# A fused perceiver block: loads in small parts, powers in PSUM, four score banks, and a reordered tail

**Profiler page.** How to read it: one execution, slowest core, us unless ns; L and a number is a source line. 1 busy time by engine, 2 the same in 40 slices (tenths; PEclk the granted TensorE clock), 3 DMA queues, 4 the chain that set the end, 5 groups by cost and what they waited for, 6 DMA issues and landing times.

```text
span 313.3 us, 5999 instructions
## 1 busy us (share of the span) xinstructions
PE 293.0 (93%) x1938; PEld 221.2 (71%) x1938; DVE 237.7 (76%) x718; ACT 220.6 (70%) x415; POOL 181.2 (58%) x192
## 2 busy tenths in 40 slices
PE   7799999999989999969999989989999967999996
PEld 7487767777757776636766656667779856979994
DVE  4356986878889988955788598689777557987676
ACT  2716799978858886993978759799966324784642
POOL 3642677877859998794899869745877022000000
PEclk9999999999979999998999999999999999999999
DMA  6999869989869799999999995987999894000000
GB/s 222 408 409 325 152 133 144 188 150 158 171 131 141 139 166 189 199 195 190 171 187 167 202 199 97 178 193 127 155 182 155 222 375 159 1 3 0 2 17 18
DMA packets 143552, 51.84 MB, mean 165 GB/s; under 512 B 136473, under 2 KB 139297, under 8 KB 142753
## 3 DMA queue, kind: packets, MB, share of 16 engines
q1 hardware_dynamic: 143232, 51.20, 78.1%
q10 hardware_dynamic: 288, 0.26, 0.2%
HBM read 17.63 MB, written 0.26 MB: 57 GB/s over the span
## 4 chain that ended last, share of the span: by engine, by line
PE 70%; DVE 11%; DMA 6%; issue 5%; ACT 3%; POOL 3%; SPq 0%; DVEq 0%; ACTq 0%; POOLq 0%
PE ps L1154 8%; PE ps L1182 8%; PE ps L1156 8%; PE ps L1155 7%; PE ps L1183 7%; PE ps L1184 7%; PE ps L874 6%; DMA pT<-p 3%; PE ps L893 3%; PE ps L1107 3%; DVE scores L1465 3%; DMA ctxT_s<-in_ctx_turned_dram 2%; PE ps L1133 2%; ACT sm L540 2%; PE ps L767 1%
## 5 line engine op out<-in xcount | busy, mean ns | idle before, releaser
L1035 POOL TENSOR_TENSOR p<-scores,p 128x512 f16<-128x512 f32 x128 | 150.2, 1196 | 55.1 <-ACT p L1265 54.4
L1465 DVE CUSTOM_DVE_ANT_0 scores<-ps,mask_bias,row_max 128x512 f32<-128x512 f32 x96 | 71.7, 747 | 31.4 <-PE ps L1156 29.9
L1182 PE MATMUL ps<-pT,ctx_hi 128*128 128x256 f16 x256 | 71.1, 278 | 2.9 <-DMA pT<-p 2.9
L1183 PE MATMUL ps<-pT,ctx_hi 128*128 128x256 f16 x256 | 70.7, 276 | 0.0
L1184 PE MATMUL ps<-pT,ctx_lo 128*128 128x256 f16 x256 | 70.5, 275 | 0.0
L1265 ACT ACTIVATE p<-scores 128x1024 f16<-128x1024 f32 x64 | 67.6, 1056 | 2.4 <-DMA pT<-p 0.7
L1154 PE MATMUL ps<-ctxT_hi,qs_hi 128*128 128x512 f32 (+1 forms) x128 | 57.3, 447 | 5.8 <-DVE row_max L1465 4.4
L1258 ACT ACTIVATE scores<-scores,neg_max,q_scale 128x1024 f32<-128x1024 f32 x32 | 39.5, 1233 | 16.6 <-DVE neg_max L1472 16.4
L1156 PE MATMUL ps<-ctxT_hi,qs_lo 128*128 128x512 f32 (+1 forms) x128 | 50.3, 393 | 0.0
L1155 PE MATMUL ps<-ctxT_lo,qs_hi 128*128 128x512 f32 (+1 forms) x128 | 50.1, 391 | 0.0
L1182 PEld LDWEIGHTS ps<-pT,ctx_hi 128*128 128x128 f16 x256 | 25.4, 99 | 24.7 <-issue 15.2
(11 more groups left out here) (188 smaller groups left out, 517.1 us busy)
## 6 DMA issues: line engine op xcount, KB each, us to landing
wq_s<-in_L_xattn_Wq_dram SPq DMA_DIRECT2D x4, 512.0 KB, 9.8
ctxT_s<-in_ctx_turned_dram SPq DMA_DIRECT2D x2, 1024.0 KB, 10.2
ctx_s<-in_ctx_dram SPq DMA_DIRECT2D x2, 1024.0 KB, 12.8
wo_s<-in_L_xattn_Wo_dram SPq DMA_DIRECT2D x2, 1024.0 KB, 15.7
pT<-p SPq DMA_TRANSPOSE x128, 3.4
gu_b<-_L_ffn_gate_up_proj_dram SPq DMA_DIRECT2D x4, 512.0 KB, 6.9
gu_a<-_L_ffn_gate_up_proj_dram SPq DMA_DIRECT2D x3, 512.0 KB, 4.1
down_b__126<-in_L_ffn_down_proj_dram SPq DMA_DIRECT2D x6, 256.0 KB, 8.2
```

Of the source, the lines that this page charges most:

```text
L1035: last = pool.tensor_tensor(p16[:, q, 1, keys], scores[:, q // 2, q % 2 * QUARTER:(q % 2 + 1) * QUARTER][:, keys], p16[:, q, 0, keys], ALU ...
L1182: pe.matmul(u_bank, ch, hi, start=(kb == 0), stop=False)
L1183: pe.matmul(u_bank, ch, lo, start=False, stop=False)
L1465: dve.tensor_tensor_reduce(scores[:, h, keys], bank(i % 2), mask_bias[:, b, keys], 1.0, row_max[:, par, i - 1:i] if i % 4 else -MASKED[b], ...
```

**Old kernel.**

| what | value |
|---|---|
| median of three runs | 314.4 us (312.41 to 315.09) |
| profiled execution | 315.08 us, span 313.3 us |
| TensorE busy | 293.0 us, 93% |
| VectorE busy | 237.7 us, 76% |
| ScalarE busy | 220.6 us, 70% |
| GpSimd busy | 181.2 us, 58% |
| w_qkv load | 768 KB in one issue, 5.7 us to landing |
| gu_a loads | 512 KB in each of three issues, 4.1 us to landing |
| a transpose of p | 3.4 us from issue to landing, 128 of them |

**Task.**

```python
x = x + xattn(layernorm(x), ctx)    # x: 2 x 128 x 256, ctx: 2 x 2048 x 128, 16 heads, 8 kv heads of 128
x = x + attn(layernorm(x))          # 16 heads of 16, unit-normed q and k, rope on even heads, causal
x = x + moe(layernorm(x))           # 8 experts of 256, top 2, all experts computed

def xattn(h, c):
    q, k, v = heads(h @ Wq), heads(c @ Wk), heads(c @ Wv)
    return merge(softmax(q @ k.T / sqrt(128)) @ v) @ Wo
def moe(h):
    gate, up = split(h @ gate_up[e] + bias[e])
    act = (clip(up) + 1) * min(gate, 7) * sigmoid(1.702 * gate)
    return sum_e(score[e] * (act @ down[e] + down_bias[e]))
```

**Patch.**

- The load of w_qkv (one issue ahead of pair 7's transposes) becomes six of 128 KB, strewn over pairs 5 to 7; the loads of experts 0 and 1 (one issue each, at pairs 11 and 13) become two halves each, at pairs 10 to 13.
- The intermediate values of the powers of q' are kept in a PSUM bank; three SBUF tiles go.
- Row 0's self-attention scores go to four banks in one step, where they were two steps of two banks.
- Row 1's context parts: VectorE scales each three slots earlier (50, 54, 58, 62), ScalarE rounds it two slots after that, where it was in the same slot, and VectorE subtracts one slot earlier than before.
- In the tail gate_up of experts can be made by halves (gu0, gu1), and the lists of TensorE, ScalarE and VectorE are reordered.

```diff
-        SCALE_AT, LOW_AT = [(5, 7, 9, 11), (53, 57, 61, 65)], [(6, 8, 10, 12), (54, 58, 62, 66)]
+        SCALE_AT, HIGH16_AT, LOW_AT = [(5, 7, 9, 11), (50, 54, 58, 62)], [(5, 7, 9, 11), (52, 56, 60, 64)], [(6, 8, 10, 12), (53, 57, 61, 65)]
...
-        S_BANK = [(2, 3, 2, 3), (2, 3, 4, 5)]
-        T_BANK = [(2, 2, 2, 2), (2, 4, 5, 2)]
+        S_BANK = [(2, 3, 4, 5), (2, 3, 4, 5)]
+        T_BANK = [(2, 4, 5, 2), (2, 4, 5, 2)]
...
-        S_SETS = [{0: (0, 1), 2: (2, 3)}, {0: (0, 1, 2, 3)}]
+        S_SETS = [{0: (0, 1, 2, 3)}, {0: (0, 1, 2, 3)}]
...
-            ("S1", "dve", 29), ("S0", "act", 29), ("S2", "pe", 30), ("S1", "act", 30), ("S2", "dve", 31), ("S3", "dve", 32),
+            ("S1", "dve", 29), ("S0", "act", 29), ("S1", "act", 30), ("S2", "dve", 31), ("S3", "dve", 32),
...
-                for ic in inner_of(b):
+                for ic in inner_of(b) if name == "gu" else [int(name[2])]:
...
-                mm.then_inc(s_("gu_pe"), 1)
+                if name != "gu0":
+                    mm.then_inc(s_("gu_pe"), 1)
...
+            def w_qkv_part(c, n):
+                cols = slice(n * D, (n + 1) * D)
+                sp.dma_start(w_qkv_s[:, c, cols], w_qkv[c * P:(c + 1) * P, cols]).then_inc(attn_w_in, 16)
+
+            def gu_part(e, c):
+                sp.dma_start(gu_a[:, e, c], gu_v[:, e, c]).then_inc(gu_in[e], 16)
...
-                if a == G - 1:
+                if a == G - 3:
                     sp.wait_ge(wprime_pe, G)
-                    sp.dma_start(w_qkv_s[:, :, :], w_qkv.rearrange("(c p) n -> p c n", p=P)).then_inc(attn_w_in, 16)
-                if a in (G + 3, G + 5):
+                if a == G + 2:
 
                     sp.wait_ge(q_split_ready, G)
-                    gu_load((a - G - 3) // 2)
                 for q in range(4):
+                    if G - 3 <= a < G and q % 2 == 0:
+                        w_qkv_part(q // 2, a - G + 3)
+                    if G + 2 <= a < G + 6 and q == 0:
+                        gu_part((a - G - 2) // 2, a % 2)
                     for piece in range(2):
                         turn(a, q, piece)
...
-                ("gu", 2), "hT1", "qk", ("gu", 3), ("gu", 4), "v", "qkTa", "qkTb", ("down", 1), "S0",
-                ("gu", 5), ("gu", 6), "T0", "T1", ("down", 2), "T2", "Y1", "T3", "R", "Y3", ("down", 3), "proj",
-                ("gu", 7), ("down", 4), "hT2", ("down", 5), "router", ("gu", 8), ("gu", 9), ("gu", 10), ("down", 6),
+                ("gu", 2), ("gu0", 3), "hT1", "qk", ("gu1", 3), "v", ("gu", 4), ("gu0", 5), "qkTa", "qkTb", ("down", 1), "S0",
+                ("gu1", 5), ("gu", 6), ("down", 2), "T0", "T1", "T2", "Y1", "T3", ("down", 3), "R", "Y3", ("down", 4), "proj",
+                ("gu", 7), ("down", 5), "hT2", "router", ("gu", 8), ("gu", 9), ("gu", 10), ("down", 6),
...
-                "hT1", ("raw", 2), ("tanh", 1), "sq", "qk", ("raw", 3), "v", ("tanh", 2), "qkTa", "qkTb", ("raw", 4),
-                ("tanh", 3), "S0", "S1", "S2", "T0", "T1", "S3", "T2", "T3", ("tanh", 4), "R", ("raw", 5),
-                ("raw", 6), ("tanh", 5), ("raw", 7), "hT2", ("tanh", 6), ("tanh", 7), ("raw", 8), ("raw", 9), "rank",
+                "hT1", ("raw", 2), ("tanh", 1), "sq", "qk", ("raw", 3), "v", ("tanh", 2), ("raw", 4), "qkTa", "qkTb",
+                ("tanh", 3), "S0", "S1", ("raw", 5), "S2", "T0", "T1", "S3", ("tanh", 4), "T2", "T3", ("raw", 6), "R", ("tanh", 5),
+                ("raw", 7), "hT2", ("tanh", 6), ("tanh", 7), ("raw", 8), ("raw", 9), "rank",
...
+                total, kept, power_, up = (bank(SCALED_BANK[1])[:, k * G:(k + 1) * G] for k in range(4))
                 dve.wait_ge(q_summed, 1)
-                dve.tensor_scalar(q_sum[:, :], bank(SCALED_BANK[1], G), Q_TINY, None, ALU.max).then_inc(q_steps, 1)
+                dve.tensor_scalar(kept, total, Q_TINY, None, ALU.max).then_inc(q_steps, 1)
                 dve.wait_ge(q_steps, 1)
-                dve.tensor_scalar(q_exp[:, :].bitcast(i32), q_sum[:, :].bitcast(i32), EXP_BITS, None, ALU.bitwise_and).then_inc(q_steps, 1)
+                dve.tensor_scalar(power_.bitcast(i32), kept.bitcast(i32), EXP_BITS, None, ALU.bitwise_and).then_inc(q_steps, 1)
                 dve.wait_ge(q_steps, 2)
...
-                dve.tensor_scalar(q_mul[:, :], q_up[:, :], ctx_down[:, 1:2], None, ALU.mult).then_inc(q_scale_ready, 1)
+                dve.tensor_scalar(q_mul[:, :], up, ctx_down[:, 1:2], None, ALU.mult).then_inc(q_scale_ready, 1)
```

More of the change, by code:

```diff
@@ L111, in perceiver_block @@
         q_top = sb("q_top", [P, G], f32)
-        q_sum = sb("q_sum", [P, G], f32)
-        q_exp = sb("q_exp", [P, G], f32)
-        q_up = sb("q_up", [P, G], f32)
         q_mul = sb("q_mul", [P, G], f32)
@@ L436, in perceiver_block @@
             (("gu", 1), "pe", 53), (("glu", 0), "dve", 57), (("raw", 1), "act", 57), (("clip", 1), "dve", 59),
-            (("bias", 0), "pe", 61), (("att_inv", 1), "dve", 61), (("x1", 1), "dve", 63), (("x1b", 1), "dve", 63),
+            (("bias", 0), "pe", 61), (("att_inv", 1), "dve", 61), (("x1", 1), "dve", 63), (("x1b", 1), "dve", 64),
             (("down", 0), "pe", 64)]
@@ L761, in pe_step @@
                 if b == 0:
-                    pe.wait_ge(attn_w_in, 32)
+                    pe.wait_ge(attn_w_in, 16 * 7)
                 else:
@@ L855, in pe_step @@
                 pe.matmul(bank(B_BANK, D), gatesT[b][0:E, :], down_b[:, :], start=True, stop=True).then_inc(s_("bias_ready"), 1)
-            elif name == "gu":
+            elif name in ("gu", "gu0", "gu1"):
                 n = expert_of(b)
@@ L859, in pe_step @@
                 if row == 0:
-                    pe.wait_ge(gu_in[e], 16)
+                    pe.wait_ge(gu_in[e], 32 if e < 2 else 16)
                 if e == 0:
@@ L1300, in body @@
                         high_ctxT16(j)
-                    if (j := ctx_step(at, SCALE_AT)) is not None:
+                    if (j := ctx_step(at, HIGH16_AT)) is not None:
                         high_ctx16(j)
@@ L1388, in power_q @@
             def power_q():
+                total, kept, power_, up = (bank(SCALED_BANK[1])[:, k * G:(k + 1) * G] for k in range(4))
                 dve.wait_ge(q_summed, 1)
-                dve.tensor_scalar(q_sum[:, :], bank(SCALED_BANK[1], G), Q_TINY, None, ALU.max).then_inc(q_steps, 1)
+                dve.tensor_scalar(kept, total, Q_TINY, None, ALU.max).then_inc(q_steps, 1)
                 dve.wait_ge(q_steps, 1)
-                dve.tensor_scalar(q_exp[:, :].bitcast(i32), q_sum[:, :].bitcast(i32), EXP_BITS, None, ALU.bitwise_and).then_inc(q_steps, 1)
+                dve.tensor_scalar(power_.bitcast(i32), kept.bitcast(i32), EXP_BITS, None, ALU.bitwise_and).then_inc(q_steps, 1)
                 dve.wait_ge(q_steps, 2)
[L1394 to L1397, removed]
+                dve.tensor_scalar(up.bitcast(i32), power_.bitcast(i32), -1.0, (254 + TOP) * ONE_EXP, ALU.mult, ALU.add).then_inc(q_steps, 1)
+                dve.tensor_scalar(q_scale[:, :], power_, SCALE * 2.0 ** -TOP, None, ALU.mult)
+                dve.tensor_scalar(q_neg[:, :], power_, -SCALE * 2.0 ** -TOP, None, ALU.mult)
                 dve.wait_ge(q_steps, 3)
-                dve.tensor_scalar(q_mul[:, :], q_up[:, :], ctx_down[:, 1:2], None, ALU.mult).then_inc(q_scale_ready, 1)
+                dve.tensor_scalar(q_mul[:, :], up, ctx_down[:, 1:2], None, ALU.mult).then_inc(q_scale_ready, 1)
             def times_q(n):
@@ L1526, in _ @@
                 "stats1", ("bias", 0), "h1", ("clip", 2), "qk", "inv0", "inv1", "inv2", "unit", ("glu", 1),
-                ("glu", 2), ("clip", 3), ("add", 0), ("add", 1), "S0", "S1", "S2", "S3", "Z0", "Z1", ("clip", 4),
-                "Z2", "Z3", "R", ("glu", 3), ("glu", 4), "yT", ("add", 2), ("clip", 5), ("add", 3), "proj", "stats2",
-                ("glu", 5), "h2", ("clip", 6), ("add", 4), ("add", 5), ("glu", 6), "router", ("clip", 7),
+                ("glu", 2), ("clip", 3), ("add", 0), "S0", "S1", ("glu", 3), ("add", 1), "S2", "S3", ("clip", 4), "Z0", "Z1",
+                ("add", 2), "Z2", "Z3", "R", ("glu", 4), ("clip", 5), "yT", ("add", 3), ("glu", 5), "proj", "stats2",
+                ("clip", 6), "h2", ("add", 4), ("glu", 6), "router", ("add", 5), ("clip", 7),
                 ("clip", 8), "rank", ("glu", 7), "weigh", "gT", ("add", 6), ("clip", 9), ("glu", 8), ("glu", 9),
```

**After the run.** The edit saved 1.3% of the run time.

The kernel after takes 309.48 us (median of four runs, 309.02 to 310.22) where the one before takes 313.86 us (four runs, 312.41 to 315.09): a ratio of 0.987, 95% interval 0.9837 to 0.9903, or 4.4 us. The profiled execution took 310.22 us, with a span of 308.5 us at a mean granted clock of 0.999; before it was 313.3 us at 0.989.

What follows compares the result with a forecast made beforehand. TensorE was taken as the bound, busy 293.0 of 313.3 us. Gains of 3.3 + 3.8 + 1.0 + 0.7 = 8.8 us, less 1 us for new waits, took 314.4 to 306.5 us; range 302.5 to 310.5 us.

Steps and rivals of the forecast that it cites:

- The powers: First main-loop pit, 84 to 88 us: PSUM operands keep VectorE's small operations from being held up; counted 3.3 us.
- The load of w_qkv: Main-loop pit, 136 to 140 us: 128 KB parts over three pairs should fit into the transposes' slack; counted 3.8 us.
- Four banks for row 0's scores: Row 0's scores: four banks drop TensorE's wait of 1.3 us for VectorE's maxima; counted 1.0 us.
- The tail: Tail: half an expert before hT1 fills a 1.2 us wait, while ScalarE's raw 5 lengthens row 1's chain; counted 0.7 us.
- ScalarE's later context parts: Row 1's context parts: rounding them later only unblocks ScalarE's queue; counted 0.
- New waits: Main loop, whose DMA is nearly full: 1 us taken off the summed gains for waits the change adds.

**Why the prediction was right on the main term and too high in the sum.**

The main cause of the gain is that the intermediate values of the powers of q' were moved from SBUF to PSUM. Alone on the kernel before, that move gave 310.93 us against 314.13 us: 3.2 us, where the whole change gave 4.4 (309.48 against 313.86 us). The forecast was 306.5 us (its own terms give 306.6), and the measured time is 3 us above it, 1 us below the upper end of its range (310.5 us). It lies inside only because the range was wide enough for the terms that missed.

- **The powers, forecast 3.3 us: right.** One small operation of VectorE took 1.08 us with its operands in SBUF and 0.17 us in PSUM, both while GpSimd was running; two more took 1.13 and 1.20 us before, and 0.16 and 0.22 us with their input in PSUM. With the chain short, TensorE is busy 4.00 of the 4 us around 86 us, where it was 1.97, and the stretch at a clock of 0.57 is gone. That the place of the operands is the cause is shown; that GpSimd was what held them is read from the overlap, as no run took GpSimd's work away. The Trainium skill, "SBUF — State Buffer", section "Who interferes with whom", says that VectorE in a two-port mode and GpSimd use one pair of SBUF ports, that the one which comes second is blocked outright, and that a tensor_scalar can be in such a mode. The trace agrees: the long ones took about as long as GpSimd's instruction of 1.2 us, and those that read PSUM were not blocked.
- **The load of w_qkv, forecast 3.8 us: the step that failed.** The prediction put the second pit, a wait of TensorE for transposes of p, down to one large load and said that small parts would fit into the transposes' slack. The load was the cause, but there is not that much slack. The single wait of 2.9 us became three, 4.1 us together. With the loads whole again the time was 310.86 us, so the parts are worth at most about 1.4 us, between runs whose intervals overlap. In the profiled executions this is not idle time (3.7 us in one wait with the whole loads) but the slow clock that stood behind the one long pit and not behind the three short ones. Without any load of w_qkv, where row attention's projections read other weights of the same shape, the kernel took 306.88 us, and two of the three waits were gone: even in parts the load costs 2.6 us.
- **Four banks for row 0's scores, forecast 1.0 us: mis-sized.** The wait of 1.3 us for VectorE's maxima went, but TensorE then waited 1.0 us for VectorE at a pair's scores and 1.4 us for ScalarE's copy of the turned probabilities. With two banks put back the time was 309.97 us, 0.5 us above and within the spread. The prediction priced the wait that went and did not ask which engine would end the next one.
- **The tail, forecast 0.7 us: not shown.** The half expert filled 0.9 of the 1.2 us ahead of the tail's step hT1. New waits for ScalarE of 0.9 and 0.3 us, where its raw 5 now stands among its exponentials, took that back, as the prediction feared but counted too low. With the three old lists the time was 309.91 us, 0.4 us above and within the spread.
- **ScalarE's later context parts, forecast 0:** with the old slots the waits in the main loop were no longer (3.6 us against 4.1). The median, 310.90 us, is 1.4 us above the kernel after, but the one execution without the slow stretch in the tail took 309.51 us. No share of the slots is shown.
- **New waits, forecast 1 us: mis-sized.** In the profiled executions TensorE's idle time fell by 2.0 us (20.3 to 18.3) with the powers alone and by only 0.6 us (to 19.7) with the whole change: the other parts together made more wait than they took away. The terms summed to 8.8 us before the 1 us came off, and 4.4 us came.

The parts other than the powers are worth 1.2 us together by the gains of 4.4 and 3.2 us, and the single comparisons above (1.4, 0.5, 0.4 and 1.4 us) cannot be added up. Much of these differences goes with the slow clock: the four executions of the kernel after had a mean clock of 0.999 or 1.000, while most of those with one part put back had 0.988 to 0.994. The one execution of the powers alone at 1.000 took 309.81 us, inside the 309.02 to 310.22 us of the kernel after. Whether the other parts make slow stretches rarer, or the kernel after had none in its four executions by chance, is open.

**What to carry to other kernels.**

A chain of tiny VectorE operations beside a busy GpSimd can cost more by being held up than by its work, and intermediates in PSUM cured that here. A wait behind a large load need not vanish when the load is cut up: here six parts left two waits of 1.3 and 1.6 us, together as long as the one of 2.9 us before, and only leaving the load out removed them. For each wait that a change removes, look up which engine would end the next one.

**What the runs showed of the hardware that was not expected.**

Waits of like length were not always followed by a slow clock. Behind the idle 2.9 us at the load of w_qkv in the kernel before, the granted clock fell to 0.60 over 4 us, that is, to half rate (1.2 GHz) for most of it; behind 2.8 us at the same load in the kernel with the powers alone it stayed at 1.00. In the tail, two kernels with a wait of 1.2 us ahead of hT1 (the powers alone, and the old tail lists) fell to 0.50 soon after it, and the kernel before, with the same wait, did not. Two others (the old context slots, and two banks again) fell to 0.50 and 0.52 behind a wait of 1.7 us for VectorE, which the kernels before and after have too without a fall. In a kernel with several such waits one profile is no proof of what the clock costs: single times of one kernel here spread by 0.5 to 2.7 us within a group of runs.
